# A graph layer with a sparse neighbour search on eight cores: sums of upper and lower halves apart, three last additions by GpSimd, flag read early, second half of own x loaded between the scan's parts

## The chip, the cores and the metric

One Trainium2 chip, all 8 cores, one launch. The time is the device time in microseconds of the slowest core; the median of the runs shown counts. The eight cores exchange nothing: each computes 512 of the 4096 output rows.

## The reference, cut to what matters

```python
h = relu(layernorm(x))                           # x: 4096 x 512
# first layer
w_q     = weight_quant((weight - mean) / std)    # 512 x 512, 3 bits
x_q     = act_quant(h)                           # 0 .. 15 levels
support = act_quant(relu(x_q @ w_q * scales))
x       = x + (adj @ support) * scales           # adj: 4096 x 4096, nearly all zero
# second layer: attention over pairs; every mask row keeps itself
h = relu(layernorm(x))
x = x + aggregator_factor @ h                    # the identity unless an adj entry is 1 or more
```

Each row of adj has its diagonal entry and about two others, all below 1. With such inputs the second layer adds relu(layernorm(x)) to x. A flag, computed in the kernel, tells whether the inputs are of this kind; where they are not, every engine branches into a general program that is not run here.

## The kernel before, in words

A core owns 512 rows of adj, held as columns: it needs `adj[rows].T`, of which only the nodes with a nonzero entry matter. Its own 512 nodes (4 tiles of 128) are always taken. Of the 3584 others it looks at the upper halves of the numbers (`scan`, 28 tiles in 4 pieces, swept by VectorE L579 and ScalarE L442), counts the nodes found, gives each a place with small matmuls (`bases` L321, `indices` L329) and gathers them, 128 per tile, with 7 indirect DMAs of GpSimd (L852) into `late_in`. The scan is treated in two phases: pieces 0 and 1 give the indices of gathers 0 to 2, pieces 2 and 3 those of gathers 3 to 6 (`index_of_found` L666, `index_of_late` L675). So there are 11 tiles of nodes: 0 to 3 own, 4 to 10 gathered.

For each tile i: VectorE takes statistics (`statistics` L550, `aggregate` L554), ScalarE the square root (`deviations` L447), VectorE the coefficients (L558), GpSimd or ScalarE normalise to integers `zq` (L844, L460), TensorE transposes (L290, 4 matmuls) into one PSUM bank, ScalarE copies that out (`copy_transposed` L424), TensorE multiplies with the weight (`products` L301, 4 matmuls of 512 columns, two banks), ScalarE scales (L431), VectorE bounds (`bound_support` L569), which makes `support[i]`. The adj tile is split in fp16 `hi` (ScalarE, `upper_halves` L438) and `lo` (VectorE, L249); `maximum` (L242) keeps a running maximum of `hi` for the flag. `sums(i, g)` (L312) adds tile i into output rows group g, g = 0 to 3, one PSUM bank each: one matmul with `hi`, one with `lo`, 88 in all. It waits for `lo_ready`, so also for what VectorE does before `lower_halves(i)`.

When a bank is complete, `row_sum(g)` (L696) adds x, then follow statistics, square root, `row_shift` (L714), `row_above` (ScalarE L466 for groups 0 to 2, VectorE L709 for group 3), `row_result(g)` (GpSimd L867 for groups 0 and 1, VectorE L720 for 2 and 3) and a store by SyncE (L283). After its last work each engine waits for the flag, loads it into a register (L83), branches over the general program and arrives at the block's end (L71); GpSimd also waits there until the four stores have landed (L116).

Each engine runs its own list, written out by hand (TensorE L344 to L421, ScalarE L476 to L537, VectorE L731 to L834, GpSimd L917 to L937, SyncE L272 to L283), in order. `keep_awake(n)` (L285) issues n matmuls of 256 columns whose result nobody reads.

## Time and profile before

| | us |
|---|---|
| median of 3 runs (lowest to highest) | 74.59 (74.31 to 75.01) |
| the profiled execution's own time | 74.81 |
| its span, slowest core (core 3) | 71.8 |
| spans of the eight cores | 69.6 to 71.8 |

| engine | busy us in the span | share |
|---|---|---|
| TensorE | 45.5 | 63% |
| VectorE | 52.8 | 74% |
| ScalarE | 35.9 | 50% |
| GpSimd | 26.2 | 37% |

The span is the time from the first to the last instruction of a core; 3.0 us of the profiled execution lie outside it. The shares are averages over stages with different limits: the loads (0 to 14 us), the scan (14 to 31), the late tiles (31 to 53.5), the remaining sums (to 63.4) and the rows and stores at the end.

### The profile page before, as it was taken

How to read it: one execution, taken by the hardware profiler on the slowest of the kernel's cores; microseconds unless marked ns; L12 is line 12 of the kernel's file. 1: busy time of each engine (PE TensorE's matmuls, PEld its weight loads, DVE VectorE, ACT ScalarE, POOL GpSimd, SP SyncE). 2: the span in 40 equal slices, each digit the busy share in tenths (PEclk: the TensorE clock that was granted, in tenths of full speed). 3: DMA queues.
4: the chain of work that ended last, by engine and by line, in shares of the span. 5: the costliest groups of instructions: out<-in, count | busy, mean ns of one | idle time of the engine just before them, and what ended most of it. 6: DMA issues, size and time to landing. Idle time of an engine off the chain costs nothing.

```text
span 71.8 us, 965 instructions; the slowest of 8 cores (69.6 to 71.8 us)
## 1 busy us (share of the span) xinstructions
PE 45.5 (63%) x245; PEld 21.7 (30%) x245; DVE 52.8 (74%) x150; ACT 35.9 (50%) x80; POOL 26.2 (37%) x50
## 2 busy tenths in 40 slices
PE   0900029909969631089999989987799999930000
PEld 0500027506335120063344434434344444400000
DVE  0004575999995997998789799999989975979500
ACT  5200000398959999305374999787652063351000
POOL 6894700058880006636870030346400007600000
PEclk9999999999999999755589999999999999999655
DMA  0799899999999800588898940000000000333140
GB/s 0 128 256 192 217 189 429 357 351 337 297 283 388 356 18 5 116 224 304 278 290 276 397 173 0 0 5 0 0 0 9 0 0 0 146 146 115 58 155 0
DMA packets 2891, 11.66 MB, mean 162 GB/s; under 512 B 320, under 2 KB 320, under 8 KB 2496
## 3 DMA queue, kind: packets, MB, share of 16 engines
q1 hardware_dynamic: 1872, 7.87, 34.9%
q0 software_dynamic: 1008, 3.67, 16.0%
q8 instruction: 4, 0.07, 0.4%
q14 instruction: 7, 0.06, 0.2%
HBM read 10.49 MB, written 1.05 MB: 161 GB/s over the span
## 4 chain that ended last, share of the span: by engine, by line
PE 25%; DVE 17%; ACT 6%; issue 5%; POOL 3%; DVEq 0%; POOLq 0%
PE psum L316 20%; POOL zq L847 3%; PE psum L308 2%; DVE o_bn L703 2%; DVE x_bn L552 2%; PE psum L298 1%; DVE in_lane L620 1%; ACT zq L463 1%; PE psum L333 1%; ACT x_sd L450 1%; ACT h L468 1%; DVE res L728 1%; DVE x L698 1%; DVE res L723 1%; DVE x_cf L563 1%
## 5 line engine op out<-in xcount | busy, mean ns | idle before, releaser
L316 PE MATMUL psum<-support,hi 128*128 128x512 f16 x44 | 18.2, 414 | 0.2 <-DVE support L571 0.2
L316 PE MATMUL psum<-support,lo 128*128 128x512 f16 x44 | 18.0, 409 | 0.0
L308 PE MATMUL psum<-wq,xqT 128*128 128x512 f16 x44 | 11.8, 390 | 0.0
L852 POOL DMA_INDIRECT late_in<-nodes,index x7 | 7.2, 1026 | 9.0 <-DVE early_index L673 6.1
L287 PE MATMUL psum<-ones,ident 128*128 128x256 f16 x33 | 7.6, 404 | 1.8 <-POOL ident L876 1.8
L428 ACT ACTIVATE xqT<-psum,byte_top 128x512 f16<-128x512 f16 x11 | 7.5, 683 | 2.1 <-PE psum L298 2.0
L435 ACT ACTIVATE sr<-psum,sc 128x512 uint16<-128x512 f32 x11 | 7.4, 682 | 2.2 <-PE psum L308 2.2
L847 POOL TENSOR_SCALAR zq<-late_in,x_cf,x_shift 128x512 uint8<-128x512 f32 x4 | 4.2, 1054 | 9.2 <-DVE x_shift L565 9.2
L298 PE MATMUL psum<-ident,zq 128*128 128x128 f16 x44 | 4.7, 235 | 3.6 <-POOL zq L847 2.8
L440 ACT ACTIVATE hi<-late_in 128x512 f16<-128x512 f32 x7 | 4.4, 625 | 4.7 <-DMA late_in<-nodes,index 4.7
L316 PEld LDWEIGHTS psum<-support,hi 128*128 128x128 f16 x44 | 4.6, 105 | 6.6 <-issue 1.7
L316 PEld LDWEIGHTS psum<-support,lo 128*128 128x128 f16 x44 | 4.6, 104 | 4.9 <-issue 1.4
L869 POOL TENSOR_TENSOR res<-h,x 128x512 f32<-128x512 f32 x2 | 2.5, 1263 | 9.3 <-ACT h L468 9.3
L847 POOL TENSOR_SCALAR zq<-x_in,x_cf,x_shift 128x512 uint8<-128x512 f32 x4 | 3.2, 808 | 6.6 <-DVE x_shift L565 6.5
L287 PEld LDWEIGHTS psum<-ones,ident 128*128 128x128 f16 x33 | 4.6, 146 | 3.4 <-POOL ident L876 1.7
L308 PEld LDWEIGHTS psum<-wq,xqT 128*128 128x128 f16 x44 | 4.0, 100 | 5.0 <-ACT xqT L428 1.1
L454 ACT ACTIVATE w_st<-w_st 128x1 f32<-128x1 f32 x1 | 0.2, 203 | 10.5 <-DVE w_st L651 10.5
L298 PEld LDWEIGHTS psum<-ident,zq 128*128 128x128 f16 x44 | 3.0, 103 | 7.5 <-POOL zq L847 5.7
L552 DVE BATCH_NORM_STATS2 x_bn<-late_in 128x6 f32<-128x512 f32 x7 | 4.8, 690 | 0.6 <-DMA late_in<-nodes,index 0.4
L583 DVE TENSOR_REDUCE heaviest<-scan 128x4 f32<-128x1024 uint32 (+2 forms) x4 | 5.1, 1271 | 0.0
L253 DVE SCALAR_TENSOR_TENSOR lo<-late_in,hi 128x512 f16<-128x512 f32 x7 | 4.9, 697 | 0.0
L338 PE MATMUL psum<-w_st,ones 128*128 128x2 f32 x2 | 0.6, 364 | 6.7 <-DVE w_st L645 6.7
(95 smaller groups left out, 79.4 us busy)
## 6 DMA issues: line engine op xcount, KB each, us to landing
scan<-adj_scan SPq DMA_DIRECT2D x2, 1024.0 KB, 14.6
scan<-adj_scan SPq DMA_DIRECT2D x2, 768.0 KB, 16.0
x_in<-own_x SPq DMA_DIRECT2D x2, 512.0 KB, 10.3
adj_in<-own_adj SPq DMA_DIRECT2D x1, 1024.0 KB, 18.7
out<-res SPq DMA_DIRECT2D x4, 256.0 KB, 2.4
par_w<-scalars_weight SPq DMA_DIRECT2D x1, 514.0 KB, 5.5
par_w<-scalars_weight SPq DMA_DIRECT2D x1, 512.0 KB, 7.2
late_in<-nodes,index POOLq DMA_INDIRECT x7, 6.6
```

The costliest lines, as they stand in the source:

```text
L253: eng.scalar_tensor_tensor(out=lo[:, i, :], in0=adj_of(i), scalar=ADJ_SCALE, in1=hi[:, i, :], op0=ALU.mult, op1=ALU.subtract).then_inc(lo_ ...
L287: pe.matmul(keep_ps, ident[:, :], ones[:, :].bitcast(F16), start=True, stop=True)
L298: mm = pe.transpose(xqT_ps[:, c * P:(c + 1) * P], zq[:, i, c * P:(c + 1) * P], ident[:, :])
L308: mm = pe.matmul(psum[:, I_BANK + i % 2, :], xqT[:, i % 2, c, :], wq[:, c, :], start=(c == 0), stop=(c == FT - 1))
L316: mm = pe.matmul(psum[:, g, :], part[:, i, g * P:(g + 1) * P], support[:, i, :], start=(i == 0 and part is hi), stop=(i == TILES - 1 and p ...
L428: act.activation(xqT[:, i % 2].rearrange("p t n -> p (t n)"), xqT_ps, ACT.Relu, bias=byte_top[:, :], scale=-1.0).then_inc(xqT_ready, 1)
L435: act.activation(sr[:, i % 2, :], psum[:, I_BANK + i % 2, :], ACT.Relu, scale=sup_coef).then_inc(sr_ready, 1)
L440: act.activation(hi[:, i, :], adj_of(i), ACT.Copy, scale=ADJ_SCALE).then_inc(hi_ready, 1)
L552: dve.bn_stats(x_bn[:, i, :], x_of(i)).then_inc(bn_written, 1)
L583: return mark(dve.tensor_reduce(heaviest[:, tiles], scan_pairs[:, tiles, :], AX.X, ALU.max))
L847: pool.tensor_scalar(zq_low[:, i, :], x_of(i), x_cf[:, i:i + 1], x_shift[:, i:i + 1], ALU.mult, ALU.add).then_inc(zq_ready, 1)
L852: pool.indirect_dma_start(late_in[:, k, :], None, nodes[:, :], bass.IndirectOffsetOnAxis(ap=index[:, k:k + 1], axis=0)).then_inc(gathered[ ...
```

## The change

- TensorE: `sums(i, g)` becomes `sums(i, g, part)`, one matmul, which waits for `hi_ready` or `lo_ready` alone. All 88 are put in a new order, nine `hi` ones ahead of `indices(1)`. `bases(0)` goes ahead of `transposes(2)`, `indices(0)` ahead of `transposes(3)`. The `keep_awake` counts change: 8, 16, 4, 2, 3 become 8, 14, 3, 3, 2, 3, 7, 4.
- each bank gets its own semaphore `summed[g]`.
- VectorE: a new order; `coefficients(1)` behind `place_found(0)`, `index_of_found` ahead of `sweep(3)`, `statistics(4)` ahead of `index_of_late` and of `lower_halves(1)`; `bound_support(3)` among the late tiles and `bound_support(6)` ahead of `statistics(10)`; `row_result(2)` is left out.
- GpSimd: `clip(0)` ahead of `normalise(0)`; `row_result(2)` added at the end (so three of the four last additions of the rows are its own).
- ScalarE: a new order; `sweep(0)` ahead of `scale_weight(3)`, `deviations(1)` behind `scale_products(0)`, `normalise(5)`, `normalise(6)` earlier.
- SyncE: x's second half is loaded behind the first two pieces of the scan; the flag is waited for and loaded between the third and the last store, the branch stays behind the last.

```diff
         load_x(0)
-        load_x(1)
         load_scan(0)
         load_scan(1)
+        load_x(1)
         load_scan(2)
...
+        for g in range(G - 1):
+            store(g)
+        general_is_needed = needed(sp)
+        store(G - 1)
+        return general_is_needed
...
+        def sums(i, g, part):
             pe.wait_ge(support_ready, i + 1)
-            pe.wait_ge(lo_ready, i + 1)
+            pe.wait_ge(hi_ready if part is hi else lo_ready, i + 1)
+            left[g] -= 1
+            mm = pe.matmul(psum[:, g, :], part[:, i, g * P:(g + 1) * P], support[:, i, :],
+                           start=(left[g] == 2 * TILES - 1), stop=(left[g] == 0))
+            if left[g] == 0:
+                mm.then_inc(summed[g], 1)
```

TensorE's list behind w_sum_all(), up to transposes(4), after:

```python
keep_awake(pe, 14); transposes(0); keep_awake(pe, 3); transposes(1); keep_awake(pe, 3)
products(0); products(1); keep_awake(pe, 2); bases(0); transposes(2); keep_awake(pe, 3)
indices(0); transposes(3); products(2); keep_awake(pe, 7); bases(1); products(3); keep_awake(pe, 4)
sums(0, 0, hi); sums(0, 1, hi); sums(0, 2, hi); sums(1, 0, hi); sums(1, 1, hi); sums(1, 2, hi)
sums(1, 3, hi); sums(0, 3, hi); sums(2, 0, hi)
indices(1)   # then 15 further sums of tiles 0 to 3, and transposes(4)
```

Behind `products(10)` stand 45 single sums: 9 until bank 0 is complete, 17 until bank 1, 32 until bank 2, then the flag's matmul and 13 of bank 3. Before it was 22 pairs: bank 0 after 5, bank 1 after 10, bank 2 after 17.

VectorE's list from `sweep(0)` to `coefficients(8)`, after:

```python
sweep(0); sweep(1); statistics(2); aggregate(2); count_found(0); statistics(3); aggregate(3)
bound_support(0); place_found(0); coefficients(1); lanes_of(0); sweep(2); index_of_found()
sweep(3); bound_support(1); count_found(1); bound_support(2); place_found(1); lanes_of(1)
lower_halves(0); statistics(4); aggregate(4); index_of_late(); lower_halves(1)
statistics(5); aggregate(5); coefficients(2); bound_support(3); coefficients(3)
statistics(6); aggregate(6); lower_halves(2); maximum(1); lower_halves(3); maximum(2)
coefficients(4); statistics(7); aggregate(7); lower_halves(4); coefficients(5); lower_halves(5)
statistics(8); aggregate(8); bound_support(4); statistics(9); aggregate(9); coefficients(6)
bound_support(5); lower_halves(6); coefficients(7); bound_support(6); statistics(10); aggregate(10)
lower_halves(7); coefficients(8); lower_halves(8); maximum(3); bound_support(7); lower_halves(9)
```

And the end of VectorE's and GpSimd's lists:

```diff
         row_sum(0)
         row_statistics(0)
         row_aggregate(0)
+        row_sum(1)
         row_shift(0)
-        row_sum(1)
...
         row_shift(2)
         row_sum(3)
-        row_result(2)
         row_statistics(3)
...
         row_result(0)
         row_result(1)
+        row_result(2)
```

## Rows read from the trace of the kernel before

**Rows 1.** The page: its first line, and TensorE's granted clock in 40 slices.

```profile
span 71.8 us, 965 instructions; the slowest of 8 cores (69.6 to 71.8 us)
...
PEclk9999999999999999755589999999999999999655
```

**Rows 2.** The chain that ended last, in order: start us, us, what.

```profile
30.73 0.92 PE psum L333 x14
31.65 6.32 PE psum L316 x18
...
53.66 7.35 PE psum L316 x34
...
66.88 0.75 DVE res L728
```

**Rows 3.** Busy time per stretch: us, each engine's busy us, granted clock, DMA.

```profile
24.00:28.00 4.00, 1.06 (x17) 0.52 (x14) 3.51 (x12) 4.00 (x16) 0.43 (x1) 1.00 0.23 96
...
31.50:36.30 4.80, 4.80 (x15) 1.74 (x14) 4.10 (x14) 1.93 (x4) 3.04 (x3) 0.50 0.86 259
36.30:41.00 4.70, 4.70 (x29) 2.32 (x28) 4.27 (x13) 3.41 (x8) 1.03 (x2) 1.00 0.99 321
```

**Rows 4.** Timeline of the scan, all engines: start us, us, engine, instruction [idle before].

```profile
19.95 1.52 POOL L847 TENSOR_SCALAR zq<-x_in,x_cf,x_shift 128x512 uint8<-128x512 f32 x2 [0.32 <-DVE x_shift L565]
...
22.50 0.24 DVE L606 SCALAR_TENSOR_TENSOR place<-count,psum,found 128x14 int16<-128x14 f32 x1 [0.81 <-PE psum L327]
...
23.26 1.21 DVE L583 TENSOR_REDUCE heaviest<-scan 128x4 f32<-128x1024 uint32 x1
...
24.39 1.08 DVE L620 TENSOR_TENSOR in_lane<-lane,place_lane 128x896 f16<-128x896 int16 x1
...
25.86 0.95 DVE L583 TENSOR_REDUCE heaviest<-scan 128x3 f32<-128x768 uint32 x1
...
27.57 1.17 POOL L852 DMA_INDIRECT late_in<-nodes,index  x1 [6.10 <-DVE early_index L673]
```

**Rows 5.** VectorE's groups of instructions from 32.8 to 49 us.

```profile
L552 DVE BATCH_NORM_STATS2 x_bn<-late_in 128x6 f32<-128x512 f32 x7 | 4.8, 690 | 0.6 <-DMA late_in<-nodes,index 0.4
L253 DVE SCALAR_TENSOR_TENSOR lo<-late_in,hi 128x512 f16<-128x512 f32 x4 | 2.8, 709 | 0.0
L565 DVE SCALAR_TENSOR_TENSOR x_shift<-x_mv,x_cf,levels 128x1 f32<-128x1 f32 x7 | 1.5, 220 | 0.2
...
L571 DVE TENSOR_SCALAR support<-sr 128x512 f16<-128x512 uint16 x3 | 0.9, 310 | 0.4 <-ACT sr L435 0.4
```

**Rows 6.** L847 by itself (ns min/median/max, first and last start us).

```profile
L847 POOL TENSOR_SCALAR zq<-late_in,x_cf,x_shift x4: 762/771/1912, 42.4 to 49.1; 128x512 uint8<-128x512 f32 x4
```

**Rows 7.** Timeline where a VectorE maximum lies beside that last normalise.

```profile
50.48 0.83 DVE L247 TENSOR_TENSOR hi_max<-hi_max,hi 128x512 uint16<-128x512 uint16 x1
```

**Rows 8.** Timeline of the end, all engines.

```profile
61.64 1.26 POOL L869 TENSOR_TENSOR res<-h,x 128x512 f32<-128x512 f32 x1 [1.11 <-ACT h L468]
...
64.39 0.69 DVE L723 TENSOR_TENSOR res<-h,x 128x512 f32<-128x512 f32 x1 [0.22 <-ACT h L468]
64.99 0.69 DVE L703 BATCH_NORM_STATS2 o_bn<-x 128x6 f32<-128x512 f32 x1
...
65.93 0.49 DVE L711 TENSOR_SCALAR h<-x,o_mv 128x512 f32<-128x512 f32 x1
```

**Rows 9.** L83, the flag's load, and L90, SyncE's branch (ns, start us).

```profile
L83 SPq TENSOR_LOAD <-need_general x1: 463/463/463, 68.1 to 68.1; - x1
...
L90 SPq COMPARE_BRANCH  x1: 45/45/45, 68.9 to 68.9; - x1
```

**Rows 10.** L71, the engines' arrival at the block's end (ns, start us).

```profile
L71 POOLq DRAIN  x1: 647/647/647, 70.3 to 70.3; - x1
L71 DVEq DRAIN  x1: 26/26/26, 71.3 to 71.3; - x1
L71 SPq DRAIN  x1: 9/9/9, 71.6 to 71.6; - x1
```

More of the change, by code:

```diff
@@ L280, in sync_fast, with store @@
         load_adj()
-        for g in range(G):
+        def store(g):
             sp.wait_ge(res_ready[g], 1)
             sp.dma_start(out[g * P:(g + 1) * P, :], res[:, g, :]).then_inc(stored, 16)
+        for g in range(G - 1):
[3 more added lines that the diff above has]
+        return general_is_needed
     def keep_awake(pe, n):
@@ L359, in tensor_fast @@
         products(3)
-        indices(0)
-        bases(1)
-        indices(1)
-        sums(0, 0)
-        sums(0, 1)
-        sums(1, 0)
-        sums(1, 1)
-        sums(0, 2)
-        sums(0, 3)
-        sums(2, 0)
-        sums(2, 1)
-        sums(1, 2)
-        transposes(4)
-        sums(3, 0)
-        sums(3, 1)
-        sums(2, 2)
+        keep_awake(pe, 4)
+        sums(0, 0, hi)
+        sums(0, 1, hi)
+        sums(0, 2, hi)
+        sums(1, 0, hi)
+        sums(1, 1, hi)
+        sums(1, 2, hi)
@@ new lines, in tensor_fast @@
+        sums(1, 3, hi)
+        sums(0, 3, hi)
+        sums(2, 0, hi)
+        indices(1)
+        sums(0, 0, lo)
+        sums(2, 1, hi)
+        sums(0, 1, lo)
+        sums(2, 2, hi)
+        sums(0, 2, lo)
+        sums(0, 3, lo)
+        sums(2, 3, hi)
+        sums(1, 3, lo)
+        sums(1, 1, lo)
+        sums(1, 0, lo)
+        sums(1, 2, lo)
+        sums(3, 0, hi)
+        sums(3, 1, hi)
+        sums(3, 2, hi)
+        sums(3, 3, hi)
+        transposes(4)
+        sums(2, 0, lo)
+        sums(2, 1, lo)
@@ L376, in tensor_fast @@
+        sums(2, 2, lo)
+        sums(2, 3, lo)
+        transposes(5)
+        sums(3, 1, lo)
+        sums(3, 0, lo)
         products(4)
-        transposes(5)
-        sums(3, 2)
-        sums(1, 3)
-        sums(4, 0)
+        sums(3, 2, lo)
+        sums(3, 3, lo)
+        transposes(6)
         products(5)
-        transposes(6)
-        sums(4, 1)
-        sums(4, 2)
-        sums(2, 3)
+        sums(4, 0, hi)
+        products(6)
         transposes(7)
-        products(6)
-        sums(5, 0)
+        sums(4, 0, lo)
@@ new lines, in tensor_fast @@
+        sums(6, 1, hi)
+        sums(8, 1, hi)
+        sums(10, 0, lo)
+        sums(10, 0, hi)
+        sums(10, 1, lo)
+        sums(9, 1, hi)
+        sums(7, 1, hi)
+        sums(4, 1, lo)
+        sums(8, 1, lo)
+        sums(10, 1, hi)
+        sums(6, 1, lo)
+        sums(9, 1, lo)
+        sums(5, 3, hi)
+        sums(5, 2, hi)
+        sums(5, 2, lo)
+        sums(9, 2, lo)
+        sums(10, 2, hi)
+        sums(7, 2, hi)
+        sums(4, 2, hi)
+        sums(8, 2, lo)
+        sums(8, 2, hi)
@@ L423, in scalar_fast @@
+        sums(7, 2, lo)
+        sums(9, 2, hi)
+        sums(4, 2, lo)
+        sums(10, 2, lo)
+        sums(6, 2, hi)
+        sums(6, 2, lo)
+        flag_sum()
+        sums(10, 3, lo)
+        sums(8, 3, hi)
+        sums(9, 3, hi)
+        sums(10, 3, hi)
+        sums(9, 3, lo)
+        sums(7, 3, lo)
+        sums(7, 3, hi)
+        sums(8, 3, lo)
+        sums(4, 3, lo)
+        sums(4, 3, hi)
+        sums(6, 3, hi)
+        sums(6, 3, lo)
+        sums(5, 3, lo)
     def scalar_fast(act):
@@ L762, in vector_fast @@
         placed = place_found(1, counted_at)
-        bound_support(3)
         lanes_of(1, placed)
         lower_halves(0)
-        maximum(1)
-        lower_halves(1)
-        totalled = index_of_late()
         statistics(4)
         aggregate(4)
-        lower_halves(2)
-        coefficients(2)
+        totalled = index_of_late()
+        lower_halves(1)
         statistics(5)
         aggregate(5)
-        lower_halves(3)
+        coefficients(2)
+        bound_support(3)
         coefficients(3)
@@ L778, in vector_fast @@
         aggregate(6)
-        lower_halves(4)
+        lower_halves(2)
+        maximum(1)
+        lower_halves(3)
         maximum(2)
+        coefficients(4)
         statistics(7)
         aggregate(7)
-        coefficients(4)
-        bound_support(4)
+        lower_halves(4)
         coefficients(5)
+        lower_halves(5)
         statistics(8)
         aggregate(8)
-        lower_halves(5)
-        maximum(3)
-        coefficients(6)
+        bound_support(4)
         statistics(9)
         aggregate(9)
+        coefficients(6)
         bound_support(5)
@@ L795, in vector_fast @@
         coefficients(7)
+        bound_support(6)
         statistics(10)
@@ L799, in vector_fast @@
         coefficients(8)
-        bound_support(6)
         lower_halves(8)
+        maximum(3)
         bound_support(7)
```

123 lines of the change are left out of this document (56 added, 67 removed).

## The prediction

> **What bounds the kernel now.** I read the page first, then the chain that ended last, the table of stretches, the timelines of the scan and of the end, VectorE's groups in the late stage, and the source lines of the flag and of the block's end. The span of the slowest core is 71.8 us and the cores spread by 2.2 us [rows 1]. No engine is full over the whole; the bound changes by stage.
>
> In the scan the chain runs over VectorE, which hands the indices to TensorE and GpSimd: from 24 to 28 us VectorE is busy 3.51 of 4.00 us while TensorE is busy 1.06 [rows 3]. The clock granted to TensorE then falls to its lower level, 1.2 GHz, and 31.5 to 36.3 us is run at 0.50 [rows 1, 3]. There 15 matmuls fill 4.8 us, and the chain holds 18 sums over 6.32 us in front of the first late transposes [rows 2, 3]; the sums at the full clock take 7.35/34 = 0.216 us each [rows 2]. In the late tiles VectorE is nearly full (4.27 of 4.70 us) and TensorE's queue must wait for what it delivers [rows 3]. Behind the last product 34 sums run without a gap to the end of bank 2, and 10 more finish bank 3 [rows 2]. Then one serial row group and its store remain.
>
> **The change part by part.** *Scan, first phase.* Gather 0 starts at 27.57 and had waited for VectorE's indices [rows 4]. Taken out from in front of it on VectorE: `sweep(3)` 0.95 and one bound 0.31 [rows 4, 5]. `coefficients(1)` is only moved. The 0.81 us for which the placing waited on TensorE [rows 4] should go too: `bases(0)` no longer stands behind `transposes(2)`, which waits for GpSimd's normalise ending at 19.95+1.52 = 21.47 [rows 4]. In exchange VectorE waits for the scaled product 0 (about 0.3, an estimate) and, in `index_of_found`, perhaps for `indices(0)`, now covered by `sweep(2)`'s 1.21 [rows 4]. Bounds: 0.9 (the waits come back) to 2.0; I take 1.4, gather 0 at about 26.2.
>
> Moving x's second half behind two pieces of the scan costs nothing if it lands before `sweep(1)` ends; its statistics are moved behind that sweep, which is the cover. Without the cover they would hold up `count_found(0)`, by at most the 0.95 to 1.21 of a sweep. `clip(0)` ahead of `normalise(0)` shifts work within GpSimd's list; the coefficients come later there too. I take nothing, with 0.3 either way.
>
> *Scan, second phase.* The same VectorE work lies ahead of `count_found(1)`, less the 0.81 wait. But `indices(1)` now stands behind a product, 11 keep-awake matmuls and nine `hi` sums. At the full clock nine sums are 9 x 0.216 = 1.9 us, laid where TensorE stood idle, and `indices(1)` (0.92) starts at about the 30.7 of before [rows 2, 3]. Queued behind it: `index_of_late`, for which VectorE waits with everything after it, and gathers 3 to 6. From nearest rows: 0.5 earlier to 1 later; I take 0.
>
> *Late tiles.* Between `statistics(4)` and the end of `coefficients(8)` VectorE now also does one `lower_halves` (0.71), two more bounds (2 x 0.31) and `index_of_late` (three small instructions, about 0.5 by the 0.22 of such a one): 1.8 us more [rows 5]. It starts 1.4 earlier, waits some 0.5 for gather 1, and saves most of the about 1.2 us idle that its groups show there [rows 5]. So 16.2 us become some 17 and end 0.1 to 0.5 us earlier. `transposes(4)` stands behind 24 sums, not 18, among them four that wait for `bound_support(3)`, but nine lie ahead of `indices(1)` and none at the low clock. The last normalise on GpSimd took 1.912 against a median of 0.771 [rows 6], beside back-to-back VectorE work, and the maximum there took 0.83 where its like took about half [rows 7]. In the new order a maximum comes right behind the first `lower_halves`. If that lets GpSimd in, 0.6 us are won; if it must wait through all, 0.4 are lost. I take 0 and keep both ends. Together the last product is 0.4 earlier.
>
> *Sums.* The number of matmuls is the same, but 45, not 44, lie behind the last product: +0.2 us. Bank 3 has 13, not 10, behind bank 2, so row group 2 gets 3 x 0.216 = 0.65 us more room in front of group 3.
>
> *Rows.* VectorE's 0.69 us addition of group 2 lies now between `row_sum(3)` and its statistics, which start at 64.99 [rows 8]. Without it and its wait they start about 0.78 earlier. GpSimd does it in 1.26 [rows 8]. With bank 2 complete 3.0 us before bank 3, its operand is there at about +0.3 us behind the end of bank 3, so it ends at +1.6. On VectorE `row_sum`, statistics and aggregate lie beside it, and `row_above(3)` starts at +1.7 (65.93-0.8 against bank 3's end at 63.4 [rows 8]). The margin is 0.1: gain 0.8, at worst 0.3.
>
> The Trainium skill (SBUF — State Buffer, section "SBUF: two separate sides") says that GpSimd and a VectorE instruction with two SBUF inputs or in a two-port mode exclude one another for a whole instruction. The 1.912 and 0.83 us agree [rows 6, 7]. By it `row_above(3)` would wait for the rest of GpSimd's addition wherever they met, and the gain would be some 0.5 instead of 0.8.
>
> *The flag.* SyncE loads it at 68.1 and branches at 68.9 [rows 9], behind the last store, and is the last engine to arrive, at 71.6, 2.7 us after its branch [rows 10]. Loading it earlier takes 0.8 us from SyncE, but VectorE arrives at 71.3 and GpSimd is through at 70.3+0.65 = 71.0 [rows 10]. What lies late next is VectorE: gain 0.3, or 0 if the two fetch their code one behind the other. In its new place the load ends about 1.2 us behind store 2, at +2.8, while result 3 is ready at 66.88+0.75-0.8 = 66.8, or +3.4 [rows 2]: covered. Without that cover it costs at most its own 0.8.
>
> Sum: -0.4 (last product) +0.2 (one more sum) -0.8 (row group 3) -0.3 (flag) = -1.3 us. The profiled execution took 74.8 us with 3.0 of it outside the span; its span would be 70.5 and its time 73.5. The median of the runs shown lies 0.2 lower, so 73.3.
>
> **The rivals.** *A, the clock falls in the scan and `indices(1)` becomes the bound (slower).* For: TensorE still stands idle between `bases(0)` and `transposes(2)`, which now waits for `coefficients(1)` and GpSimd, over 2 us; and 14 keep-awake matmuls, not 16, lead up to the first transposes. In the rows the clock fell after a stretch with 1.06 of 4.00 us busy [rows 3]. Against: from the second transposes on TensorE is nearly filled up to `indices(1)`. Price: at 0.50 the product, four of the keep-awakes and the nine sums cost about 0.9+0.4+1.9 = 3.2 us more, all of it ahead of `indices(1)`, and VectorE stands in `index_of_late`. Some 0.6 are won back as the gathers have landed: 73.3+2.6 = 75.9. It decides from the point where `indices(1)` starts more than about 0.5 us later than 30.7. One core is enough, as the slowest counts. The Trainium skill (TensorE: Matmul & The Clock Gate, section "What's actually happening") has the throttled state as the default that activity releases; the 0.50 after the idle stretch agrees [rows 3], and by it the filled queue would keep the clock.
>
> *B, VectorE eats it (no change).* Its extra 1.8 us count in full, as landings and ScalarE set the waits, and GpSimd's last normalise waits longer: last product 0.6 to 1.0 later instead of 0.4 earlier, 73.3+1.2 = 74.5. For: VectorE is busy 91% there [rows 3]. Against: the earlier start.
>
> *C, the tail gives little.* GpSimd and `row_above(3)` collide, or the branch fetches queue up: 0.3+0.3 lost, 73.9.
>
> *D, GpSimd gets in early.* The last normalise saves 0.6 more: 72.7.
>
> **How the numbers follow.** Forecast 0.36, A 0.23, B 0.20, C 0.10, D 0.11. The likeliest gives 73.3. Its own range is 72.6 to 74.1; to leave out no more than 2 in 10 the whole range goes from 72.1 (D with the scan's upper bound) to 75.9 (A). One per cent, 0.75 us, is about what a measurement can tell from no change: under 73.85 is faster (forecast nearly all, D, half of C: 0.52), up to 75.3 the same (B and the rest: 0.25), above it slower (A: 0.23).
>
> **What would show it.** In the profile after: gather 0 issued near 26.2 and gather 3 no later than 32.7; granted clock 1.00 from 28 to 36 us; the coefficients of tile 10 ready at about 48.6; L869 three times; statistics of group 3 right behind `row_sum(3)`; SyncE's flag load ahead of its last store, and VectorE the last to arrive. The prediction is wrong if the clock is low while the nine sums run, if VectorE waits at L679, or if the last product ends later than 53.7.

## The result and the profile after

The changed kernel takes 77.44 us, median of 6 runs (76.33 to 78.20), where the kernel before took 74.75 beside it (74.31 to 75.19, 6 runs). The ratio is 1.029, 95% interval 1.020 to 1.038: slower, and outside the range that I had given. The profiled execution took 77.65 us. The ratios leave out the executions in which a die was slowed or the time was over 1.5% above the kernel's fastest, the medians and the traces do not, so a ratio need not be the quotient of the two medians beside it.

The page of the changed kernel, its head and the granted clock; the line of before is in [rows 1]:

```profile
span 74.8 us, 1031 instructions; the slowest of 8 cores (70.8 to 74.8 us)
...
PEclk9999999999999955579999999999999999999855
```

The spread between the cores has grown from 2.2 to 4.0 us (4.0 to 5.2 in all six executions). The clock falls sooner than before, in slices 15 to 18; on the median core it is low for 6.8 us in the scan in both kernels. It also rises later: the first record of the full clock begins at 20.1 us on the median core, at 14.3 before. PEclk counts the slices ahead of that record as full; the matmuls shown further down say that they were not. Busy time per stretch, core 5 of the changed kernel, columns as in [rows 3]:

```profile
24.00:28.00 4.00, 1.38 (x11) 0.92 (x12) 3.06 (x8) 1.86 (x8) 2.41 (x2) 0.76 0.28 109
28.00:33.70 5.70, 5.70 (x38) 3.46 (x37) 3.58 (x15) 3.50 (x11) 3.04 (x3) 0.57 0.35 98
31.50:36.30 4.80, 4.80 (x36) 2.61 (x35) 4.00 (x10) 4.05 (x8) 1.43 (x2) 0.86 0.92 259
```

From 28 to 33.7 us TensorE is now full, at a clock of 0.57, and VectorE works 3.58 of 5.70 us. Before, VectorE led the scan [rows 3]. The chain that ended last passed over to TensorE and GpSimd (core 5; start us, us, what):

```profile
24.90 1.67 POOL zq L902
26.62 0.61 PE psum L305 x4
27.23 0.64 PE psum L294 x3
27.87 0.85 PE psum L342 x14
...
29.26 1.71 PE psum L315 x4
30.96 1.49 PE psum L294 x7
...
32.49 1.13 PE psum L315 x4
33.62 0.44 PE psum L294 x4
34.05 1.94 PE psum L325 x9
35.99 0.55 PE psum L342 x14
...
37.16 1.39 POOL late_in L907
```

It runs through the second normalise, `transposes(2)` (L305), `indices(0)` (L342), `products(2)`, seven keep-awakes (L294), `products(3)`, four keep-awakes and nine sums to `indices(1)`, and then gather 3 (L907). Timeline of the scan on the same core, which shows what each waited for:

```profile
19.23 3.58 PE L315 MATMUL psum<-wq,xqT 128*128 128x512 f16 x8
...
21.90 0.29 DVE L627 TENSOR_SCALAR support<-sr 128x512 f16<-128x512 uint16 x1 [1.39 <-ACT sr L491]
...
23.16 0.24 DVE L662 SCALAR_TENSOR_TENSOR place<-count,psum,found 128x14 int16<-128x14 f32 x1 [0.96 <-PE psum L336]
...
24.64 1.08 DVE L676 TENSOR_TENSOR in_lane<-lane,place_lane 128x896 f16<-128x896 int16 x1
24.90 2.41 POOL L902 TENSOR_SCALAR zq<-x_in,x_cf,x_shift 128x512 uint8<-128x512 f32 x2 [5.39 <-DVE x_shift L621]
...
26.62 0.61 PE L305 MATMUL psum<-ident,zq 128*128 128x128 f16 x4 [3.57 <-POOL zq L902]
...
29.61 1.17 POOL L907 DMA_INDIRECT late_in<-nodes,index  x1 [2.30 <-DVE early_index L729]
...
36.57 0.32 DVE L735 SCALAR_TENSOR_TENSOR index<-psum,early_index 64x4 uint32<-64x4 f32 x2 [0.27 <-PE psum L342]
```

`coefficients(1)` delivers x_shift of tile 2 at 24.7 us. GpSimd had waited 5.39 us for it, and TensorE then waits 3.57 for GpSimd. The operands of `indices(0)` were ready at 25.99 (`in_lane` at 25.72), and it starts at 27.80, behind the transposes. Before, the second pair of normalises began at 19.95, where it now begins at 24.90, and gather 0 at 27.57 [rows 4]; it is now at 29.61. Gather 3 was issued at 32.72 on core 3 of the kernel before and is now issued at 37.16.

VectorE had waited before that too: 1.39 us for the scaled product 0 and 0.96 for `bases(0)`. Both stand on TensorE, whose eight matmuls of `products(0)` and `products(1)` start 0.45 us apart (3.58/8), the low level. On core 3 of the kernel before, the four of `products(1)` start 0.26 us apart:

```profile
21.01 1.03 PE L308 MATMUL psum<-wq,xqT 128*128 128x512 f16 x4
```

The end did what it was to do. Timeline of the end, core 5; its like before is [rows 8]:

```profile
67.61 0.75 DVE L754 SCALAR_TENSOR_TENSOR x<-psum,out_scale,x_in 128x512 f32<-128x512 f32 x1 [0.56 <-PE psum L325]
67.98 1.26 POOL L924 TENSOR_TENSOR res<-h,x 128x512 f32<-128x512 f32 x1 [1.42 <-ACT h L524]
68.39 0.69 DVE L759 BATCH_NORM_STATS2 o_bn<-x 128x6 f32<-128x512 f32 x1
69.12 0.18 DVE L763 BATCH_NORM_AGGREGATE o_mv<-o_bn 128x2 f32<-128x6 f32 x1
69.34 0.30 ACT L514 ACTIVATE o_st<-o_mv,eps 128x1 f32<-128x1 f32 x1 [1.44 <-DVE o_mv L763]
69.34 0.49 DVE L767 TENSOR_SCALAR h<-x,o_mv 128x512 f32<-128x512 f32 x1
```

The statistics of group 3 follow `row_sum(3)` at once, and GpSimd's addition ends (69.24) just before `row_above(3)` starts.

**Where the time went.** One core is not a fair sample, as the cores differ by 4 us. So I read the start of the same steps on all eight cores of each profiled execution and took medians. "Weights" is ScalarE's first scaling of a weight, which comes from loads at the start; its median lies between 12.4 and 13.3 us in the executions profiled; what follows is counted from it where runs are compared. The products count by their ends.

| median of 8 cores, us | before | after |
|---|---|---|
| weights ready, from the span's start | 12.80 | 13.22 |
| weights to product 0 | 5.87 | 6.97 |
| weights to the operands of `indices(0)` | 11.54 | 11.49 |
| weights to gather 0 | 13.4 | 15.1 |
| weights to gather 3 | 18.53 | 22.52 |
| weights to last product | 39.26 | 41.34 |
| last product to bank 3 complete | 9.72 | 10.42 |
| bank 3 complete to result 3 | 4.26 | 3.31 |
| result 3 to the end | 4.14 | 4.18 |

Gather 0 is 1.7 us later, and that arises in TensorE's list: the operands of `indices(0)` are there at the same time as before, and then wait 1.8 us instead of 0.05. They do not come sooner, though VectorE has a sweep less in front of them, as VectorE now waits elsewhere, differently from core to core: up to 1.4 us for product 0 (before none), up to 1.0 for `bases(0)` (before 0.81), and up to 1.5, 0.8 on the median core, for x's second half to land (before none). Gather 3 is 4.0 us later, of which half is won back by the last product (+2.1); the sums cost 0.7 more; the row group gives 0.95; the flag gives nothing. With the weights' 0.4 this makes 0.42+2.08+0.70-0.95+0.04 = 2.3 us on the median core; the slowest core stands further off than before.

### The profile page after: what moved, and what is told of

It is laid out like the page before. It is cut to its first block, busy times and chain, and to the rows that moved or that the text cites. A ratio compares the mean times of both kernels' runs of the same rounds, so it can differ in the third digit from the quotient of the medians.

```text
span 74.8 us, 1031 instructions; the slowest of 8 cores (70.8 to 74.8 us)
## 1 busy us (share of the span) xinstructions
PE 48.2 (64%) x256; PEld 24.0 (32%) x256; DVE 52.2 (70%) x149; ACT 36.5 (49%) x80; POOL 28.6 (38%) x51
## 4 chain that ended last, share of the span: by engine, by line
PE 33%; DMA 24%; DVE 22%; POOL 7%; issue 7%; SPq 1%; DVEq 0%; POOLq 0%
PE psum L325 15%; DMA x_in<-own_x 13%; DMA late_in<-nodes,index 11%; PE psum L315 8%; PE psum L294 5%; DVE lo L254 4%; DVE x_bn L608 4%; POOL zq L902 3%; POOL late_in L907 3%; PE psum L305 2%; DVE x_cf L619 2%; PE psum L342 2%; DVE hi_max L248 2%; DVE x_shift L621 1%; SPq L271 1%
## 5 line engine op out<-in xcount | busy, mean ns | idle before, releaser
L325 PE MATMUL psum<-support,hi 128*128 128x512 f16 x44 | 13.5, 380 | 2.4 <-DVE support L627 2.4
L325 PE MATMUL psum<-support,lo 128*128 128x512 f16 x44 | 13.8, 380 | 1.1 <-DVE lo L254 0.8
L315 PE MATMUL psum<-wq,xqT 128*128 128x512 f16 x44 | 13.9, 454 | 0.0
L294 PE MATMUL psum<-ones,ident 128*128 128x256 f16 x44 | 10.3, 399 | 1.8 <-POOL ident L931 1.8
L907 POOL DMA_INDIRECT late_in<-nodes,index x7 | 7.2, 1034 | 7.6 <-DVE index L735 4.0
L305 PE MATMUL psum<-ident,zq 128*128 128x128 f16 x44 | 5.1, 251 | 7.5 <-POOL zq L902 6.6
L924 POOL TENSOR_TENSOR res<-h,x 128x512 f32<-128x512 f32 x3 | 3.8, 1266 | 10.7 <-ACT h L524 10.7
L294 PEld LDWEIGHTS psum<-ones,ident 128*128 128x128 f16 x44 | 6.1, 145 | 4.7 <-POOL ident L931 1.7
L305 PEld LDWEIGHTS psum<-ident,zq 128*128 128x128 f16 x44 | 3.3, 109 | 10.5 <-POOL zq L902 8.1
L315 PEld LDWEIGHTS psum<-wq,xqT 128*128 128x128 f16 x44 | 4.7, 114 | 4.9 <-issue 2.5
L902 POOL TENSOR_SCALAR zq<-x_in,x_cf,x_shift 128x512 uint8<-128x512 f32 x4 | 4.0, 992 | 6.1 <-DVE x_shift L621 6.0
L969 POOL TENSOR_SCALAR wq<-w_int 128x512 f16<-128x512 int8 x4 | 2.5, 613 | 6.8 <-DVE w_int L719 6.5
## 6 DMA issues: line engine op xcount, KB each, us to landing
scan<-adj_scan SPq DMA_DIRECT2D x2, 1024.0 KB, 14.9
x_in<-own_x SPq DMA_DIRECT2D x2, 512.0 KB, 12.4
```

The lines of the kernel that those rows point to most:

```text
L294: pe.matmul(keep_ps, ident[:, :], ones[:, :].bitcast(F16), start=True, stop=True)
L305: mm = pe.transpose(xqT_ps[:, c * P:(c + 1) * P], zq[:, i, c * P:(c + 1) * P], ident[:, :])
L315: mm = pe.matmul(psum[:, I_BANK + i % 2, :], xqT[:, i % 2, c, :], wq[:, c, :], start=(c == 0), stop=(c == FT - 1))
L325: mm = pe.matmul(psum[:, g, :], part[:, i, g * P:(g + 1) * P], support[:, i, :], start=(left[g] == 2 * TILES - 1), stop=(left[g] == 0))
L902: pool.tensor_scalar(zq_low[:, i, :], x_of(i), x_cf[:, i:i + 1], x_shift[:, i:i + 1], ALU.mult, ALU.add).then_inc(zq_ready, 1)
L907: pool.indirect_dma_start(late_in[:, k, :], None, nodes[:, :], bass.IndirectOffsetOnAxis(ap=index[:, k:k + 1], axis=0)).then_inc(gathered[ ...
```

## The experiments

Theory T: the queue places in the scan cost the time, and the tail gains. Rivals: the clock alone; the late tiles or the tail. A further one, the later load of x's second half, has no run of its own. Experiments that begin "after" change the changed kernel, the others the kernel before. Ratios are to the kernel before on the same chip, with 95% interval.

**e1: the tail alone.** On the kernel before:

```diff
-            sync_fast(sp)
-            with sp.If(needed(sp)):
+            general_is_needed = sync_fast(sp, needed)
+            with sp.If(general_is_needed):
 ...
         row_sum(3)
-        row_result(2)
         row_statistics(3)
 ...
         row_result(1)        # GpSimd's list
+        row_result(2)
```

> The kernel before with only the changes of the end: the addition of row group 2 by GpSimd, and SyncE's flag read between the third and the last store. Theory (the tail is what the change gains, the scan is what it loses): group 3's statistics start about 0.8 us earlier and the last engine arrives 0.25 to 0.3 us earlier, so about 73.6 us against 74.7, ratio 0.985. Rival (the branches' code fetches or the port shared by GpSimd and VectorE eat it): 74.4 to 74.7, ratio over 0.995.

Measured: 74.39 against 74.96 us, ratio 0.984 (0.975 to 0.994), from three of its ten runs: a gain, so the loss lies elsewhere. e12 and e16, which contain the same edit, stand at 0.991 and 0.979. Bank 3 to result 3 fell by 0.68 us, not by 0.95. Timeline of the end, core 7 (the slowest):

```profile
64.52 0.74 DVE L704 SCALAR_TENSOR_TENSOR x<-psum,out_scale,x_in 128x512 f32<-128x512 f32 x1
...
65.53 1.26 POOL L874 TENSOR_TENSOR res<-h,x 128x512 f32<-128x512 f32 x1 [1.52 <-ACT h L474]
...
66.24 0.83 DVE L717 TENSOR_SCALAR h<-x,o_mv 128x512 f32<-128x512 f32 x1
```

Here bank 3 has only 10 sums behind bank 2, GpSimd's addition ends at 66.79, and `row_above(3)` takes 0.83 instead of 0.49 us beside it. The three more sums of the changed kernel give the room.

But the end moved away from result 3: 4.49 us against 4.14 before. The engines' arrival at the block's end, core 7:

```profile
L71 POOLq COMPARE_BRANCH  x1: 38/38/38, 71.1 to 71.1; - x1
L71 POOLq DRAIN  x1: 647/647/647, 71.3 to 71.3; - x1
L71 SPq DRAIN  x1: 8/8/8, 71.5 to 71.5; - x1
L71 DVEq DRAIN  x1: 27/27/27, 72.0 to 72.0; - x1
```

SyncE is no longer last, as forecast. GpSimd, which waits for the landings, reaches its branch at 71.1, when the last store has landed (71.09, issued at 68.09: 3.0 us). On core 1 of the same execution it is the last:

```profile
L71 SPq DRAIN  x1: 9/9/9, 69.2 to 69.2; - x1
L71 DVEq DRAIN  x1: 26/26/26, 69.7 to 69.7; - x1
L71 POOLq DRAIN  x1: 647/647/647, 70.2 to 70.2; - x1
```

Its last store took 4.1 us to land (65.86 to 69.99). Before, the last store was issued 2.56 us behind the one ahead of it and landed after 2.5 to 2.8 us; in e1 it is issued 1.27 us behind and lands after 2.7 to 4.1, in the changed kernel 1.64 behind and after 2.6 to 3.5.

**e2: indices(1) ahead of the nine sums.**

```diff
         products(3)
-        keep_awake(pe, 4)
+        indices(1)
         sums(0, 0, hi)
 ...
         sums(2, 0, hi)
-        indices(1)
```

> The changed kernel with indices(1) ahead of the four keep-awake matmuls' place and of the nine hi sums (the four keep-awakes left out). In the changed kernel's trace its operand was there at 34.9 us and it started at 35.9. Theory A (the work put ahead of indices(1) is the main loss): gathers 3 to 6 start 2.5 us or more earlier, 75.0 us. Theory B (the lateness comes from upstream, bases(0) to transposes(2)): only the 1.0 us between operand and start is won, 76.4 us against 77.4.

Measured: 76.92 us, 1.024 (1.014 to 1.034). The wait behind the sums is gone (`indices(1)` starts 0.05 us behind its operand, not 0.96), yet gather 3 is only 0.3 us earlier (22.26 from the weights) and the last product is even 0.9 us later (42.21). The operand itself is late: the work between it and `indices(1)` is not the main loss.

**e3: coefficients(1) sooner.**

```diff
+        coefficients(1)      # VectorE
         bound_support(0)
         placed = place_found(0, counted_at)
-        coefficients(1)
 ...
-        scale_products(0)    # ScalarE
         deviations(1)
+        scale_products(0)
```

> The changed kernel with coefficients(1) ahead of bound_support(0) on VectorE (where it waited 1.4 us for ScalarE) and deviations(1) ahead of scale_products(0) on ScalarE. Theory B (the gap of 3.6 us on TensorE in front of transposes(2), which stands ahead of indices(0), is the main loss, directly and by the clock that falls after it): tile 2 is normalised about 2.5 us earlier, gather 0 about 1.7 us earlier, the clock stays up in most cores, 74.5 us or less. Theory A: gather 0 earlier, but gather 3 still late, 76.5 us.

Measured: 76.31 us, 1.010 (1.003 to 1.017), beside e2 on the same chip. The ratio rests on three of its twelve runs; the median of all twelve is 1.018 times that of before. Transposes of tile 2 start 2.20 us behind `bases(0)`, not 3.76 (before: 1.43 ahead of it), gather 3 is at 21.24 and the last product at 40.28, 1.1 us sooner. Timeline on core 0:

```profile
19.66 0.70 DVE L608 BATCH_NORM_STATS2 x_bn<-x_in 128x6 f32<-128x512 f32 x1 [1.33 <-DMA x_in<-own_x]
...
23.23 1.53 POOL L902 TENSOR_SCALAR zq<-x_in,x_cf,x_shift 128x512 uint8<-128x512 f32 x2 [3.79 <-DVE x_shift L621]
24.06 0.61 PE L305 MATMUL psum<-ident,zq 128*128 128x128 f16 x4 [0.83 <-POOL zq L902]
```

Of TensorE's idle time 0.83 us is left on this core, 2.0 on the median one. The two normalises take 1.53 together instead of 2.41, as neither meets `in_lane` here; on the other seven cores they take 1.75. By the last product this place gave back more than any other single edit. What holds VectorE up now is x's second half: it waits 1.33 us for its landing here, 1.25 on the median core, and gather 0 stands at 14.09, still 0.7 later than before.

**e4: the idle time filled with keep-awakes.**

```diff
         bases(0)
+        keep_awake(pe, 16)
         transposes(2)
```

> The changed kernel with 16 more keep-awake matmuls between bases(0) and transposes(2), so that TensorE works in the gap and nothing is moved. If the clock is the carrier of the loss: granted clock 1.00 from 23 to 33 us, indices(1) 2 to 2.5 us earlier, 75.3 us. If it is the wait itself (tile 2's coefficients late, whatever the clock): 77.0 us or no change, gather 0 at the same time.

Measured: 76.32 us, 1.018 (1.011 to 1.026). Core 6, busy time per stretch:

```profile
24.00:28.00 4.00, 2.20 (x33) 1.60 (x31) 3.16 (x8) 2.46 (x12) 2.41 (x2) 1.00 0.37 158
28.00:33.70 5.70, 5.30 (x34) 2.66 (x30) 5.03 (x17) 4.91 (x12) 3.05 (x3) 1.00 0.60 134
```

On this core and six others the clock is full from 24 to 33.7 us. Gather 3 is 1.3 us sooner (21.21) on the median core, the last product only 0.4. So the clock is a part of the loss, but 2.7 of gather 3's 4.0 us remain at a full clock: tile 2's transposes still start 3.76 us behind `bases(0)`.

The time itself does not tell what a full clock is worth, as on four cores (0, 2, 3 and 6, the slowest among them) the clock fell later instead, for 3.4 us between 37 and 44 us. Their last product comes at 41.6 to 42.6 us. On cores 1, 5 and 7, whose clock stayed full from 24 us on, it comes at 40.2 to 40.4, which is 1.0 sooner than the changed kernel's median and 1.0 later than before. Cores 2 and 6 of the changed kernel point the same way: once the clock falls in the scan it is low for 3.4 us on them, not 6.8, and they have gather 3 at 20.9 and 20.5 and the last product at 40.1 and 39.4, where the other six have 21.9 to 23.1 and 40.5 to 43.1. These are cores of single executions, so this is a hint that about half of the last product's delay goes with the clock, and no proof.

**e5 and e6: indices(0) ahead of transposes(2); then both indices first.**

```diff
         bases(0)
+        indices(0)
         transposes(2)
         keep_awake(pe, 3)
-        indices(0)
         transposes(3)
         products(2)
-        keep_awake(pe, 7)    # e6 only, from here
         bases(1)
         products(3)
-        keep_awake(pe, 4)
+        indices(1)
         sums(0, 0, hi)       # the nine sums follow
 ...
-        indices(1)
```

> The changed kernel with indices(0) ahead of transposes(2), directly behind bases(0). In the changed kernel its operand was there 1.7 us (median of cores) before it ran. Theory B1 (one matmul group queued behind a wait on GpSimd's normalise holds up VectorE in index_of_found and all behind it): gather 0 1.6 us earlier, lanes 1 and gather 3 1.0 to 1.6 us earlier, 76.0 us. Rival (the clock and products(2), which stay where they are, set bases(1)): gather 0 earlier, gather 3 within 0.4 us of the changed kernel's, 77.2 us.

> The same, and bases(1) without the seven keep-awake matmuls ahead of it, and indices(1) directly behind products(3) without the four keep-awakes, ahead of the nine hi sums. Theory B1 with A: gather 3 about 3 us earlier than in the changed kernel, near where it was before the change, 74.9 us. If the clock, now lower still for want of keep-awakes, is the carrier: 76.5 us.

Measured: e5 76.58 us, 1.019 (1.010 to 1.027); e6 76.43, 1.018 (1.010 to 1.027). Neither repairs it. In e5 gather 0 comes at 13.45 us, as before the change, gather 3 does not move (22.43). So the repaired queue place gives back gather 0's 1.7 us, and nothing of the 1.4 that the shorter VectorE list was to gain shows. In e6 gather 3 comes 1.9 us sooner (20.67) and the last product does not (41.46): what the indices win, products and sums lose behind them. Core 2 of e6, the slowest:

```profile
28.00:33.70 5.70, 4.14 (x16) 1.54 (x14) 3.49 (x12) 3.79 (x11) 3.04 (x3) 0.50 0.54 155
31.50:36.30 4.80, 4.21 (x22) 1.84 (x23) 4.69 (x15) 3.85 (x8) 0.76 (x2) 0.50 0.81 304
```

TensorE stands at 0.50 through both stretches and is not even full, since it waits for operands with its index steps in front. On the median core the clock is low for 10.2 us, in the changed kernel for 6.8.

**e7: all lists of before up to the second scan phase, the rest of the changed kernel.** The orders on SyncE, TensorE (up to `indices(1)`), VectorE, ScalarE and GpSimd are those of before; sums, late tiles and tail stay. On VectorE, for one:

```diff
-        scale_first_weight()
-        last_sweep = sweep(0)
-        last_sweep = sweep(1)
+        scale_first_weight()
 ...
+        last_sweep = sweep(0)
+        coefficients(1)
+        last_sweep = sweep(1)
+        counted_at = count_found(0, last_sweep)
```

> All lists of the kernel before up to lanes_of(1), indices(1) and the fourth upper half (VectorE, TensorE, ScalarE, GpSimd, and the load order); behind that the changed kernel (split sums in their new order, late tiles, tail). If the whole loss lies in the front: gather 3 as before the change, and what the forecast had for the rest (late tiles about even, tail -1.1): 73.5 us, ratio 0.983. If the late tiles' order loses too: 74.5 to 75.5 us. If it gains by itself (GpSimd's last normalise gets in sooner, 0.7 us between the last coefficients and the last product): 72.8 us.

Measured: 75.69 against 75.21 us, 1.010 (1.001 to 1.019). On the same chip e5 and e6 stood at 1.019 and 1.018: the scan's order, the place of x's load included, makes a large part of the loss and not all. `indices(1)` starts 0.05 us behind its operand again, yet gather 3 stands at 19.96, 1.4 later than before.

**e8: 22 keep-awakes at the start instead of 14.**

> The changed kernel with 22 keep-awake matmuls instead of 14 ahead of transposes(0), which fills the 2.2 to 2.7 us in which TensorE waits for tile 0. If the late rise of the clock (median 20.1 us, before 14.3) costs: the clock rises 3 to 6 us earlier, product 0 and bases(0) 0.8 to 1.4 us earlier, 76.3 us. If it does not, because other waits take its place: 77.2 us.

Measured: 77.48 us in the median, but from 75.69 to 78.82, and no ratio can be given. The trace of its profiled execution says more: the full clock begins at 14.9 us on the median core, product 0 comes 5.86 us behind the weights, gather 0 13.94, gather 3 21.23, the last product 40.64. These are 1.1, 1.2, 1.3 and 0.7 sooner than in the changed kernel, with the queue places untouched, and VectorE then waits 1.25 us for x's second half. So the late rise of the clock costs something in the scan; how much of the time is not shown.

**e9: index_of_late ahead of statistics(4), on e7.**

```diff
         lower_halves(0)
+        totalled = index_of_late()
         statistics(4)
         aggregate(4)
-        totalled = index_of_late()
```

> The kernel e7 (front of before, rest of the changed one) with index_of_late ahead of statistics(4) on VectorE again. In e7 gathers 3 to 6 started 1.6 us later than before the change (median of cores, 32.95 against 31.30) although indices(1) ran at the same time: VectorE stood in statistics(4), which waits for gather 0 to land. Theory C (that wait carries e7's loss): gather 3 about 1.5 us earlier, last product 1.0 us or more earlier, 74.3 us, ratio 0.99. Rival (VectorE's extra work in the late tiles): gather 3 earlier, last product within 0.4 us of e7's, 75.5 us.

Measured: 74.99 against 75.18 us, 0.998 (0.991 to 1.004). Gather 3 on e7 (core 6):

```profile
33.59 0.29 DVE L732 SCALAR_TENSOR_TENSOR index<-psum,early_index 64x4 uint32<-64x4 f32 x2
...
34.15 1.39 POOL L904 DMA_INDIRECT late_in<-nodes,index  x1 [2.69 <-DVE index L732]
```

and on e9 (core 0):

```profile
31.73 0.32 DVE L732 SCALAR_TENSOR_TENSOR index<-psum,early_index 64x4 uint32<-64x4 f32 x2 [0.45 <-PE psum L342]
...
32.32 0.94 POOL L904 DMA_INDIRECT late_in<-nodes,index  x1 [1.10 <-DVE index L732]
```

On e7 the index stood behind statistics that wait for gather 0's landing (the row is shown at e11); on e9 it follows TensorE, and gather 3 is 1.6 us sooner (18.34, as before). In the changed kernel itself `indices(1)` is so late that this wait is hidden on core 5 (index at 36.57, right behind `indices(1)`): it appears only once the scan is repaired. Of the 1.6 us the last product shows 0.3.

**e10: three sums ahead of sums(9, 0), on e9.**

```diff
-        sums(9, 0, hi)
-        sums(9, 0, lo)
         sums(7, 1, lo)
 ...
         sums(8, 1, hi)
+        sums(9, 0, hi)
+        sums(9, 0, lo)
```

> The kernel e9 with sums(7,1,lo), (6,1,hi) and (8,1,hi) ahead of the two of tile 9 in bank 0. In the changed kernel every core stands 0.69 us (0.47 more than a sum's slot) in front of sums(9,0,hi) behind the last product, for bound_support(9). If that wait only has to be filled: 10.4 us from the last product to the end of bank 3 become 9.95, and the time is 0.45 us under e9's. If bank 0 complete later costs more, as the row groups queue: no difference.

Measured: 74.78 us, 0.996 (0.989 to 1.003), and last product to bank 3 10.41 against 10.42. What costs 0.7 there is seen in the changed kernel, TensorE on core 5:

```profile
56.12 1.03 PE L315 MATMUL psum<-wq,xqT 128*128 128x512 f16 x4
56.99 0.38 PE L325 MATMUL psum<-support,hi 128*128 128x512 f16 x1
57.20 0.38 PE L325 MATMUL psum<-support,lo 128*128 128x512 f16 x1
57.89 0.39 PE L325 MATMUL psum<-support,hi 128*128 128x512 f16 x1 [0.31 <-DVE support L627]
```

The starts of two sums lie 57.89-57.20 = 0.69 us apart where 0.216 is the rule: 0.47 us of waiting for a bound, and 0.22 for the 45th sum. Moving `sums(9, 0)` only hands the wait to tile 10's bound.

**e11: the reverse of e9 on the kernel before.**

```diff
         lower_halves(1)
-        totalled = index_of_late()
         statistics(4)
         aggregate(4)
+        totalled = index_of_late()
```

> The kernel before with a single edit: statistics(4) and aggregate(4) ahead of index_of_late. Gather 0 landed 0.1 us ahead of statistics(4) in the slowest core, so the edit costs two instructions (0.9 us) of delay for gathers 3 to 6, more in cores where it lands later. Theory C: gather 3 starts 0.9 to 1.4 us later, 75.5 to 75.9 us, ratio 1.01 to 1.015. Rival (the later gathers have slack, as VectorE reads them 1 to 3.6 us behind their landing): gather 3 later, time as before within 0.3 us.

Timeline of VectorE on core 1:

```profile
32.07 0.69 DVE L552 BATCH_NORM_STATS2 x_bn<-late_in 128x6 f32<-128x512 f32 x1 [0.65 <-DMA late_in<-nodes,index]
...
32.90 0.29 DVE L679 SCALAR_TENSOR_TENSOR index<-psum,early_index 64x4 uint32<-64x4 f32 x2
```

The statistics wait for gather 0's landing, and the index behind them.

Measured: 75.24 against 75.18 us, 1.001 (0.994 to 1.009). The step costs gather 3 what e9 gave (19.89 against 18.53), the last product 0.5, and the time nothing that this interval can show. So the 1.2 points between e7 and e9, whose intervals overlap, are not all to be put down to it.

**e12: e1 with the maximum ahead of the bound.**

```diff
         lower_halves(8)
+        maximum(4)
         bound_support(7)
         lower_halves(9)
-        maximum(4)
```

> The kernel e1 (before with the new tail) with maximum(4) ahead of bound_support(7), right behind lower_halves(8). In the changed kernel GpSimd's last normalise took 1.45 us against 1.91, and the last product came 4.02 us behind the last coefficients against 4.70. If the place of the first maximum behind lower_halves lets GpSimd in sooner: 1.45 us or less and the last product 0.5 to 0.7 us earlier relative to the coefficients, 73.3 us, ratio 0.977. If it is bound_support(6), no longer there, that did it: 1.91 us again and e1's time.

Measured: 74.39 us, 0.991 (0.983 to 0.999). GpSimd's last normalise takes 1.65 us, where e1 has 1.91 and the changed kernel 1.45, so the place of the maximum is a part of that gain. Tile 10's coefficients to its product take 4.43 instead of 4.70 us; bank 3 then comes 10.15 instead of 9.72 behind the product, as `bound_support(7)` now stands behind the maximum. What the one gives the other takes. All kernels with the whole new order have 4.02.

**e13: transposes(4) behind 18 sums, on e9.**

```diff
         sums(1, 1, lo)
+        transposes(4)
         sums(1, 0, lo)
 ...
         sums(3, 3, hi)
-        transposes(4)
```

> The kernel e9 with transposes(4) behind 18 sums, as before the change, not behind 24 of which four wait for bound_support(3). In e9 tile 4 was normalised about 1.8 us before its transposes, and ScalarE and VectorE stood behind its copy (1.0 and 0.9 us). Theory D (these six sums, run at the low clock, are what the late tiles lose): transposes(4) 1.3 us or more earlier, last product 0.8 us earlier, 74.2 us, ratio 0.988. Rival (VectorE's own additional work sets the last coefficients): transposes(4) earlier, last product within 0.3 us of e9's, 75.0 us.

Measured: 74.94 against 75.93 us, 0.987 (0.978 to 0.996); the last product at 39.05, 0.75 sooner than in e9.

**e14: four repairs in the changed order.** e3, e6, e9's and e13's edits together on the changed kernel.

> The changed kernel with all repairs that keep its idea: coefficients(1) ahead of bound_support(0), indices(0) ahead of transposes(2), bases(1) and indices(1) without keep-awakes or hi sums ahead of them, index_of_late ahead of statistics(4), transposes(4) behind 18 sums. If the loss is these queue places and nothing else: gather 3 near its time before the change, 73.8 to 74.3 us, ratio 0.985 or less. If the new order of the scan loses by itself (x's second half loaded later, tile 2 and 3 normalised later): 75.5 us.

Measured: 77.08 us, 1.016 (1.008 to 1.024): it fails. With `indices(0)` in front of them the transposes of tile 2 begin at 26.30, 4.88 us behind `bases(0)`; the clock stays low for 13.7 us (median) and the last product is at 41.57. VectorE waits 1.37 us for x's second half on the median core. The outcome is the one expected for a new order of the scan that loses by itself. The repairs do not add up: whichever of the two waiting steps stands first in TensorE's list, the other stands behind a wait.

**e15: the flag alone.** e1's first part, with the group's addition left on VectorE.

> The kernel before with SyncE's flag read alone moved between the third and the last store. As the forecast had it: VectorE becomes the last to arrive, 0.25 to 0.3 us won, ratio 0.996. Rival: the code fetches behind the two branches queue and nothing is won; or the load delays the last store, up to 0.8 us lost, ratio 1.00 to 1.01.

Measured: 76.14 against 75.93 us, with too wide a scatter for a ratio. The trace tells: result 3 to the end is 3.90 on the median core and 3.83 to 4.00 on all, against 4.14 (4.10 to 4.34). Gain 0.24, where the stores still stand 2.56 us apart.

**e16: e1 with transposes(4) two sum calls sooner.**

```diff
         sums(2, 0)
+        transposes(4)
         sums(2, 1)
         sums(1, 2)
-        transposes(4)
```

> The kernel e1 (before with the new tail) with transposes(4) two pairs of sums sooner, which at the low clock are 4 x 0.43 = 1.7 us. Theory D: transposes(4) 1 us or more earlier, last product up to 0.5 us earlier, 73.5 us. Rival (VectorE sets the last coefficients whatever TensorE does): no difference from e1, 74.0 us.

Measured: 74.14 against 75.93 us, 0.979 (0.971 to 0.988), the lowest ratio of all and faster than the kernel before. e1 on another chip had 0.984 with an overlapping interval, and though `transposes(4)` comes 1.0 us sooner, the last product is 0.1 us from e1's, so what the transposes add is not shown.

## Why the prediction was wrong

- **Gather 0 at about 26.2, 1.4 earlier (scan, first phase): the step that failed.** It came 1.7 us later, counted from the weights, in two halves.
  - *The queue place, 1.8 us.* I took out the VectorE work ahead of the placing and wrote that `coefficients(1)` "is only moved". It was moved behind the placing, it feeds GpSimd's normalise, that feeds `transposes(2)`, and `indices(0)` stands behind those in TensorE's list. I had named this idle time, "over 2 us", but as a risk to the clock, and not as a wait in front of the indices. It was 3.57 us. e5 takes this place away and gather 0 is back at 13.45. e3 moves `coefficients(1)` back by two places and stands at 1.010, where the changed kernel has 1.029 on its chip and e2 1.024 on e3's own.
  - *The lead of 1.4 us, of which nothing came.* The operands of `indices(0)` were there when they were before. I had the 0.81 us wait for `bases(0)` gone and 0.3 us for product 0. They were up to 0.96 and 1.39 us (core 5), because product 0 came 1.1 us later: tile 0 is transposed 0.7 us later, now that `clip(0)` stands ahead of `normalise(0)`, and the clock had not yet risen (e8). And "costs nothing if it lands before `sweep(1)` ends" had a condition that did not hold: on six of eight cores x's second half landed later, and `count_found(0)` waited behind its statistics, 0.8 us on the median core. I had taken all of this as nothing, "with 0.3 either way".
- **indices(1) at about 30.7, bounds -0.5 to +1.** It came at 35.9 on core 5, 4.7 us later than before on the median core, counted from the weights. My working began with TensorE idle at 28 us; it was full from there, at 0.57, where I had read the low level only from 31.5 on [rows 3]. The nine sums and four keep-awakes in front cost no more than 0.96 of it (e2).
- **Normalise beside VectorE in the scan: not costed.** The first normalise took 1.67 beside `in_lane` instead of 0.77. I had used this very exclusion in the late tiles and at the tail only. The Trainium skill (SBUF — State Buffer, section "SBUF: two separate sides") says that a GpSimd instruction and a VectorE one with two SBUF inputs or in a two-port mode lock each other out for the whole instruction. The 1.67 agrees: `in_lane` ends at 25.72, and 0.77 us later is 26.49 against 26.57. The 0.83 of `row_above(3)` in e1 is longer than its 0.49, but a full wait for the addition's end at 66.79 would have made it 1.04.
- **The late tiles, end 0.1 to 0.5 earlier.** Half of gather 3's delay was taken up there, more than the 0.6 that I allowed. The 1.8 us of extra VectorE work did not become the bound, so rival B fell: in e13, with the scan of before, the last product comes 0.2 earlier than before. But the 24 sums ahead of `transposes(4)`, which I held for free, cost some 0.75 where nothing else was late (e13 against e9); on the kernel before, the like move gave 0.1 (e16).
- **The last normalise, -0.6 to +0.4, taken as 0.** Rival D's mechanism is real: 1.45 us instead of 1.912 [rows 6], and 4.02 against 4.70 from the coefficients to the product, -0.68.
- **Sums +0.2.** +0.70: the extra sum was right, and the wait for a bound was not looked for. It eats what the last normalise won.
- **Row group 3, -0.8.** -0.95, and -0.68 without the room of the three sums: the term and its margin of 0.1 us held.
- **The flag, -0.3.** -0.24 when alone. Together with the row group it was nil: I did not ask what happens to the last store when it comes close behind another, and who waits for its landing. In the changed kernel, as in e1, the end is no nearer to result 3 than before.
- **The rivals.** A was right in its kind, a fallen clock and a late `indices(1)`. Its price, 2.6 us over the forecast, was too small (77.44 against 75.9): it had the idle time only as a cause of the low clock, and e4 shows that the wait remains at a full clock. The clock did fall where TensorE stood idle: 0.76 with 1.38 of 4.00 us busy, against 1.00 in e4 with 2.20, and 0.57 in the stretch behind it. The filled queue, which I had counted against A, did not keep the clock: the idle time lay ahead of it.

What stays open: how much of the loss the clock makes by itself. e4 shifts gather 3 by 1.3 us and its ratio by 1.1 points, with intervals that overlap, and met a low clock later on four cores. Open too is what the later load of x costs: only e7 puts it back, together with the rest, and in e3, e8 and e14 it is what VectorE waits for once TensorE's waits are gone (1.25 to 1.4 us on the median core). Also not tried is an order in which `coefficients(1)` has its old place and all else is new.

## What to carry to other kernels

When a step is moved back in one engine's list, follow its result through the other engines to the first list where something urgent is queued behind the consumer; the cost stands there, not in the list that was edited. A wait that one repair uncovers (e9 behind e7) and a gain that a neighbour takes (the flag, the last normalise) are normal in a list written by hand, so try each part alone: here two edits of the tail were worth 1.6% and the reordering of the scan cost more than that. Judge the order over all cores, since the slowest one sets the time and the new order had nearly doubled the spread; and read a cover ("it lands in time") on each of them, as x's second half came too late on six of eight.

## What I had not expected of the hardware

- The landing of a 256 KB store went with its distance from the one ahead: 2.5 to 2.8 us when issued 2.56 us behind it, 2.7 to 4.1 at 1.27 us. The Trainium skill (SBUF — State Buffer, section "The DMA setup-cost knee") gives each transfer a fixed 2 us or so, mostly until the target confirms the last byte; the 2.5 us agree, and the 4.1 are beyond it.
- The same GpSimd normalise took 1.91, 1.65 or 1.45 us depending on the order of VectorE's instructions beside it (before, e12, after).
- The low stretch of TensorE's clock is not the same on the eight cores of one execution: 3.4 or 6.8 us in the scan of the changed kernel. With more work put into the idle time (e4) it came only at 37 to 44 us on four of the cores.
